# First attention: the projections four batches ahead, and the parts of K read in eight-row transfers

**Trace summary.** The page is one execution under the profiler, slowest core; times in us unless marked ns, Lnnn a source line. Parts: engine busy times, 40 slices in busy tenths (PEclk is TensorE's granted clock), DMA queues, the critical chain, the costliest instruction groups (busy, mean ns, idle before and its releaser), DMA issues. The chain is left out here.

```text
span 1148.3 us, 18519 instructions
## 1 busy us (share of the span) xinstructions
PE 947.4 (83%) x6113; PEld 672.2 (59%) x6135; DVE 748.5 (65%) x1319; ACT 421.8 (37%) x688; POOL 367.3 (32%) x483
## 2 busy tenths in 40 slices
PE   3689779778866659999999999999995467777997
PEld 3255446545544447777777777777774245545775
DVE  6667567667756564788568856885456558875454
ACT  4155446445536213222222222222223134435543
POOL 7444353444414312322222222222227233223000
PEclk9599899889887869999999999999997589999999
DMA  6322322232211110101010101000003889870011
GB/s 181 85 47 60 82 60 67 60 80 56 51 43 42 44 44 1 43 1 44 1 43 0 43 0 43 0 27 13 1 1 111 90 92 99 97 73 3 1 37 37
DMA packets 60617, 54.57 MB, mean 48 GB/s; under 512 B 17166, under 2 KB 58414, under 8 KB 59026
## 3 DMA queue, kind: packets, MB, share of 16 engines
q1 hardware_dynamic: 56674, 51.37, 22.9%
q10 hardware_dynamic: 3888, 2.49, 0.8%
HBM read 30.85 MB, written 9.47 MB: 35 GB/s over the span
## 5 line engine op out<-in xcount | busy, mean ns | idle before, releaser
L656 POOL TENSOR_TENSOR hid_lo<-hid,hid_hi 128x512 fp32r<-128x512 f32 x96 | 126.2, 1315 | 362.3 <-ACT hid_hi L906 362.3
L1071 DVE TENSOR_REDUCE row_max<-psum 128x2 f32<-128x512 f32 x256 | 160.8, 684 | 76.5 <-PE psum L1536 76.0
L1641 PE MATMUL psum<-XT_hi,wgu_hi 128*128 128x512 f32 x384 | 165.8, 432 | 0.0
L839 ACT ACTIVATE probs<-psum 128x1024 f32<-128x1024 f32 x128 | 125.1, 1022 | 106.1 <-PE psum L1564 106.0
L1642 PE MATMUL psum<-XT_lo,wgu_hi 128*128 128x512 f32 x384 | 152.5, 397 | 0.0
L1643 PE MATMUL psum<-XT_hi,wgu_lo 128*128 128x512 f32 x384 | 152.5, 397 | 0.0
L1536 PE MATMUL psum<-Kst,Qst 96*128 96x256 bf16 x512 | 100.4, 310 | 59.5 <-DMA Kst<-st_scratch 56.6
L914 ACT ACTIVATE silu_g<-psum 128x512 f32<-128x512 f32 x96 | 57.6, 600 | 230.5 <-PE psum L1643 230.4
L1300 DVE TENSOR_TENSOR gated<-psum,silu_g 128x512 f32<-128x512 f32 x96 | 66.1, 688 | 91.7 <-PE psum L1643 70.4
L1307 DVE TENSOR_TENSOR hid<-psum,gated 128x512 f32<-128x512 f32 x96 | 66.3, 691 | 60.0 <-PE psum L1728 42.4
L1536 PEld LDWEIGHTS psum<-Kst,Qst 96*128 96x128 bf16 x512 | 48.6, 108 | 90.8 <-issue 40.6
(11 more groups left out here) (289 smaller groups left out, 1725.8 us busy)
## 6 DMA issues: line engine op xcount, KB each, us to landing
st_scratch<-parts SPq DMA_DIRECT2D x16, 384.0 KB, 2.8
Qg<-parts_g SPq DMA_DIRECT2D x48, 128.0 KB, 6.0
Kg<-parts_g SPq DMA_DIRECT2D x48, 128.0 KB, 6.4
Qst<-st_scratch SPq DMA_DIRECT2D x16, 192.0 KB
Kst<-st_scratch SPq DMA_DIRECT2D x16, 192.0 KB
raw_gu<-_L_ffn_gate_up_proj_dram SPq DMA_DIRECT2D x32, 96.0 KB, 2.0
raw_d<-in_L_ffn_down_proj_dram SPq DMA_DIRECT2D x16, 192.0 KB, 2.9
X<-in_x_dram SPq DMA_DIRECT2D x4, 512.0 KB, 4.7
```

Of the source, the lines that this page charges most:

```text
L656: nc.gpsimd.tensor_tensor(hid_lo[:, rs % 3, :], hid[:, rs % 2, :], hid_hi[:, rs % 3, :].bitcast(FP32), ALU.subtract).then_inc(hid_lo_done, 1)
L839: nc.scalar.activation(probs[:, (c // 2) % 2, 2 * (c % 2):2 * (c % 2) + 2, :], pair, ACT.Exp, scale=float(L0_HD) ** -0.5).then_inc(exp_don ...
L1071: nc.vector.tensor_reduce(row_max[:, h, :], front_bank(n + h).rearrange("p (t m) -> p t m", t=2), AX.X, ALU.max).then_inc(front_used, 1)
L1641: mm(out_ap, w_hi_ap, m_hi, start=first, stop=False)
```

**Old kernel.**

| what | value |
|---|---|
| median of three runs | 1154.66 us |
| profiled execution, its own time | 1150.09 us |
| profiled execution, span | 1148.3 us |
| PE busy | 947.4 us (83%) |
| DVE busy | 748.5 us (65%) |
| ACT busy | 421.8 us (37%) |
| POOL busy | 367.3 us (32%) |
| score rows (L1536, PE, 512 matmuls) | 100.4 us, 59.5 us idle before them |

**Task.**

```python
def reference(x, ctx_2048, g_xattn, g_ffn, ...):
    ...
    # first attention, 16 batches; x and ctx are 16 x 128 x 256 (model width 128, 256 positions), 16 heads of width 8
    def _L0_xattn_ref(query, key, value, encoding, Wq, bq, Wk, bk, Wv, bv, Wm, bm):
        ...
        q = proj(Wq, bq, query).reshape(b, HD, H, n)
        k = proj(Wk, bk, key).reshape(b, HD, H, n)
        v = proj(Wv, bv, value).reshape(b, HD, H, n)
        q = jnp.transpose(apply_cached_rotary_emb(encoding, jnp.transpose(q, (0, 2, 3, 1))), (0, 3, 1, 2))
        k = jnp.transpose(apply_cached_rotary_emb(encoding, jnp.transpose(k, (0, 2, 3, 1))), (0, 3, 1, 2))
        scores = jnp.einsum('bdhn,bdhm->bhnm', q, k) / np.float32(np.sqrt(HD))
        prob = jax.nn.softmax(scores, axis=-1)
        x = jnp.einsum('bhnm,bdhm->bdhn', prob, v)
        out = jnp.einsum('oi,bin->bon', Wm, x.reshape(b, d_model, n)) + bm[None, :, None]
        return out
    ...
    # then a mixture of experts (32 experts, top 8), a causal second attention and a gated feed-forward
```

**Change tried.** The projections of Q and K (both the plain and the turned) and their cutting into parts move from three to four batches ahead; V stays at three. Storing the parts and reading them back become two steps: the store of batch b+4 follows its split, and the read of batch b+3 is issued when the scores of batch b are done. The prologue projects and splits a fourth batch. K's stack is read by six transfers of eight rows, each from one contiguous part, in place of three transfers of 24, 16 and 8 rows that repeated one part; Q's three transfers stay. The loop has three turns of three iterations in place of four, and iterations 10 to 15 are written out. Only lines that follow from the new counts are left out below.

```diff
@@ -41,10 +41,12 @@
 
 TERMS = [(0, 0), (1, 0), (2, 0), (0, 1), (1, 1), (0, 2)]
 Q_RUNS = ((0, 0, 3), (3, 0, 2), (5, 0, 1))
-K_RUNS = ((0, 0, 3), (3, 1, 2), (5, 2, 1))
+K_RUNS = tuple((t, j, 1) for t, (i, j) in enumerate(TERMS))
 STACK = 96
 MAXROW = STACK
 FRONT_BANKS = (0, 1, 7)
+AHEAD = 4
+ROWS_FROM = 11
 PER0 = {"unit": 21, "dve": 17, "act": 4}
 TWO_ONES = float(np.array([0x3F803F80], np.uint32).view(np.float32)[0])
 VPAD = 16
...
@@ -54,8 +56,8 @@
 
     rows = [("row", h) for h in range(L0_HEADS)] if b + 1 < B else []
     out = ["out"] if b >= 1 else []
-    a = b + 3 < B
-    return rows + out + (["max"] if b + 1 < B else []) + (["qk", "v", "rot"] if a else [])
+    q, v = b + AHEAD < B, b + 3 < B
+    return rows + out + (["max"] if b + 1 < B else []) + (["qk"] if q else []) + (["v"] if v else []) + (["rot"] if q else [])
 
 
 def front_reader(name):
...
@@ -63,7 +65,7 @@
     return "dve" if name == "out" or name[0] == "row" else "act"
 
 
-PROLOGUE = ["qk", "rot", "v"] * 3 + [("row", h) for h in range(L0_HEADS)] + ["max"]
+PROLOGUE = ["qk", "rot", "v"] * 3 + ["qk", "rot"] + [("row", h) for h in range(L0_HEADS)] + ["max"]
 FRONT = PROLOGUE + [u for b in range(B) for u in front_units(b)] + ["out"]
 FRONT_FIRST = [len(PROLOGUE) + sum(len(front_units(i)) for i in range(b)) for b in range(B + 1)]
 
...
@@ -428,9 +430,16 @@
                 slot = rb % 3
                 hold(sp, split_ready, b + 1)
                 if rb >= 3:
-                    hold(sp, scores_ready, b * 8 - 16)
+                    hold(sp, stack_ready, b * 144 - 288)
+                if rb >= 1:
+                    hold(sp, stack_stored, b * 16)
                 sp.dma_start(st_scratch[slot].rearrange("q i d (h n) -> (d h) (q i) n", n=D),
                              parts[:].rearrange("p q i n -> p (q i) n")).then_inc(stack_stored, 16)
+
+            def unstack(b, rb):
+                slot = rb % 3
+                if rb >= 3:
+                    hold(sp, scores_ready, b * 8 - 16)
                 hold(sp, stack_stored, b * 16 + 16)
                 if rb == 0:
                     sp.wait_ge(stacks_cleared, 1)
...
@@ -439,26 +448,30 @@
                     sp.wait_ge(stacks_cleared, 2)
                     sp.wait_ge(k_later, 1)
                 if rb >= 1:
-                    hold(sp, stack_ready, b * 96)
+                    hold(sp, stack_ready, b * 144)
                 for q, (st, runs) in enumerate(((Qst, Q_RUNS), (Kst, K_RUNS))):
                     for t, i, n in runs:
                         rows = slice(L0_HD * t, L0_HD * (t + n))
-                        part = st_scratch[slot][q, i:i + n] if q == 0 else st_scratch[slot][q, i:i + 1].broadcast_to([n, L0_HD, L0_HEADS * D])
                         sp.dma_start(st[rows, slot, :, :].rearrange("p h n -> p (h n)"),
-                                     part).then_inc(stack_ready, 16)
-
-            stack(0, 0)
-            stack(1, 1)
-            stack(2, 2)
+                                     st_scratch[slot][q, i:i + n].rearrange("i d x -> (i d) x")).then_inc(stack_ready, 16)
+
+            for b in range(3):
+                stack(b, b)
+                unstack(b, b)
+            stack(3, 3)
 
             def iteration(b, rb):
                 if rb + 3 < B:
-                    stack(b + 3, rb + 3)
+                    unstack(b + 3, rb + 3)
+                if rb + AHEAD < B:
+                    stack(b + AHEAD, rb + AHEAD)
 
             iteration(0, 0)
             with sp.Fori(0, TURNS0) as turn:
                 for rb in LOOP0:
                     iteration(turn * 3 + rb, rb)
+            for b in range(10, B):
+                iteration(b, b)
 
 
             sp.wait_ge(front_used, LAST0)
...
@@ -607,20 +620,21 @@
                 rstd_of(4 * i, 4, 4 * i + 4, i)
             split(pool, nc.gpsimd, 2, 2, copied(6), copied(7))
             split_max(0, 0, front_count(len(PROLOGUE) - 2, "dve"))
+            split(pool, nc.gpsimd, 3, 3, copied(9), copied(10))
             rstd_of(12, 4, 16, 3)
 
             def iteration(b, rb):
                 if rb + 1 < B:
                     split_max(b + 1, rb + 1, lift(b, rb, "dve", front_count(unit(rb, ("row", L0_HEADS - 1)), "dve")))
-                if rb + 3 < B:
-                    split(pool, nc.gpsimd, b + 3, rb + 3, lift(b, rb, "act", copied(unit(rb, "qk"))),
+                if rb + AHEAD < B:
+                    split(pool, nc.gpsimd, b + AHEAD, rb + AHEAD, lift(b, rb, "act", copied(unit(rb, "qk"))),
                           lift(b, rb, "act", copied(unit(rb, "rot"))))
 
             iteration(0, 0)
             with pool.Fori(0, TURNS0) as turn:
                 for rb in LOOP0:
                     iteration(turn * 3 + rb, rb)
-            for b in range(13, B):
+            for b in range(10, B):
                 iteration(b, b)
 
 
...
@@ -765,7 +779,7 @@
                 if rb < 3:
                     act.dma_start(CB[:, rb % 3, :], ctx_in[b]).then_inc(ctx_first[rb], 16)
                     return
-                act.wait_ge(front_ready, lift(b - 3, rb - 3, "unit", 3 * (rb - 2) if rb < 6 else FRONT_FIRST[rb - 5]))
+                act.wait_ge(front_ready, 3 if rb == 3 else lift(b - AHEAD, rb - AHEAD, "unit", FRONT_FIRST[max(rb - 5, 0)]))
                 if rb >= 4:
                     act.wait_ge(ctx_loaded, b * 16 - 48)
                 act.dma_start(CB[:, rb % 3, :], ctx_in[b]).then_inc(ctx_loaded, 16)
...
@@ -825,6 +839,11 @@
                 for _ in copy_qk(b, b, (3 * b, 3 * b + 1), 0, 0):
                     pass
                 copy_v(b, b, 3 * b + 2, 0, 0)
+                if b == 0:
+                    load_ctx(3, 3)
+                    normalize(3, 3)
+            for _ in copy_qk(3, 3, (9, 10), 0, 0):
+                pass
             act.wait_ge(w_late, 64)
             nc.scalar.activation(tanh_g[:], tanh_g[:], ACT.Tanh).then_inc(tanh_ready, 1)
             maxima(0, 0, len(PROLOGUE) - 1, 0, 0)
...
@@ -838,18 +857,20 @@
                     pair = psum[:, 2 + 2 * (c % 2):4 + 2 * (c % 2), :]
                     nc.scalar.activation(probs[:, (c // 2) % 2, 2 * (c % 2):2 * (c % 2) + 2, :], pair, ACT.Exp,
                                          scale=float(L0_HD) ** -0.5).then_inc(exp_done, 1)
-                    if c == 1 and rb + 3 < B:
-                        load_ctx(b + 3, rb + 3)
-                        normalize(b + 3, rb + 3)
+                    if c == 1 and rb + AHEAD < B:
+                        load_ctx(b + AHEAD, rb + AHEAD)
+                        normalize(b + AHEAD, rb + AHEAD)
                 if rb + 1 < B:
                     maxima(b + 1, rb + 1, unit(rb, "max"), b, rb)
+                if rb + AHEAD < B:
+                    halves = copy_qk(b + AHEAD, rb + AHEAD, (unit(rb, "qk"), unit(rb, "rot")), b, rb)
+                    next(halves)
                 if rb + 3 < B:
-                    halves = copy_qk(b + 3, rb + 3, (unit(rb, "qk"), unit(rb, "rot")), b, rb)
-                    next(halves)
                     copy_v(b + 3, rb + 3, unit(rb, "v"), b, rb)
+                if rb + AHEAD < B:
                     for _ in halves:
                         pass
-                if 1 <= rb < B - 3:
+                if 1 <= rb < 10:
                     act.wait_ge(stats_new, b)
                     nc.scalar.copy(mv[:, bass.ds(b - 1, 1), :], mv_new[:].unsqueeze(1)).then_inc(stats_ready, 1)
 
...
@@ -1530,7 +1551,7 @@
 
                 slot = rb % 3
                 if h == 0:
-                    pe.wait_ge(stack_ready, b * 96 + 96)
+                    pe.wait_ge(stack_ready, b * 144 + 144)
                 free(b0, rb0, n)
                 for t in range(2):
                     last = mm(front_bank(n)[:, D * t:D * t + D], Qst[0:STACK, slot, h, 128 * t:128 * t + 128],
...
@@ -1585,13 +1606,15 @@
                 for turned in range(2):
                     write_q(3 * b + turned, b, b, turned, 0, 0)
                 write_v(3 * b + 2, b, b, 0, 0)
+            for turned in range(2):
+                write_q(9 + turned, 3, 3, turned, 0, 0)
             pe.wait_ge(prep_dve, 9)
             for c in range(2):
                 last = nc.tensor.transpose(psum[:, 3, 128 * c:128 * c + 128],
                                            Wm_cols[:, c].rearrange("p g s r -> p (g s r)"), ident[:])
             last.then_inc(prep_psum, 1)
             for h in range(L0_HEADS):
-                write_row(h, 9 + h, 0, 0, 0, 0)
+                write_row(h, ROWS_FROM + h, 0, 0, 0, 0)
             write_max(len(PROLOGUE) - 1, 0, 0, 0)
             pe.wait_ge(prep_read, 8)
 
...
@@ -1615,16 +1638,18 @@
                 values(b, rb, 3)
                 if rb + 1 < B:
                     write_max(unit(rb, "max"), b + 1, b, rb)
+                if rb + AHEAD < B:
+                    write_q(unit(rb, "qk"), b + AHEAD, rb + AHEAD, 0, b, rb)
                 if rb + 3 < B:
-                    write_q(unit(rb, "qk"), b + 3, rb + 3, 0, b, rb)
```

(11 more changed lines are left out.)

**Effect.** New time over old: 1.0237, so slower.

The kernel became slower: 1182.58 us, the median of four runs (1179.6 to 1187.41), against 1155.52 us for the kernel before beside it; ratio 1.0237, 95% interval 1.0198 to 1.0276. The profiled execution has a span of 1179.4 us, where it was 1148.3; the one of before, 1150.09 us, was quicker than the median of its kernel, so the spans lie 31.1 us apart and the medians 27.1.

What follows compares the result with a forecast made beforehand. The prediction took TensorE as nearly always busy in the first attention, its stack waits on the path to the end. It summed 1154.7 - 53 + 6 + 4 = 1112 us and expected 1111 us, between 1098 and 1128.

Steps and rivals of the forecast that it cites:

- the waits for the stack and their worth: First attention: all seven TensorE waits for the stack go, 7 x 7.5 = 53 us off the end.
- the room to land: First attention: stack reads, issued some 5 us before the iteration's end, have about 10 us to spare at 11.7 us landing.
- the collision: First attention loop: reads always fall on the maxima's small transfer; 0.3 us more in each of 13 iterations, 4 us.
- strongest rival: First attention: maxima queue behind nine reads, 4 us in 13 iterations; time ends near 1160 us; no own chance, slower 0.05.
- the prologue: Before the first exponentials: GpSimd's fourth split, 8 us, precedes the last rstd; with the maxima's transfer beside it, 6 us.
- the earlier landing of the first stack: Prologue: it balances batch 0's score rows waiting for the copying of the fourth batch's projections; no size given.

**Why the prediction was wrong.**

The forecast was 1111 us, from 1098 to 1128, and faster; the time was 1182.58 us, 2.37% slower.

**The main cause.** The change issues the reads of the next stack, 768 KB, when the scores of a batch are done, about 3.5 us ahead of a 24 KB transfer of row maxima that the next scores cannot start without. The small transfer lands only when the reads have ended, 5.9 to 7.9 us after its issue in place of 2.9. TensorE's waits for it grew from 6.9 us in eight times to 66.3 us in 15 times. With nothing changed but that the reads wait until the maxima have landed, the wait fell from 69.4 to 16.0 us (16 times each, the whole stage), the mean iteration from 22.0 to 16.4 us, and the kernel to 1110.13 us: 72.5 us from the order of two transfers.

**Right: the waits for the stack and their worth.** The forecast took off seven waits at 7.5 us, 53 us. They went. With the reads held back behind the maxima, the stage from the first iteration's store of parts on took 49.7 us less than in the kernel before: 290.5 us (73.28 to 363.82) became 240.9 us (84.80 to 325.69), and the mean iteration became 16.4 us, where the forecast had read 16.5 us from one without a wait.

**Right: the room to land.** The forecast gave the reads about 10 us to spare at 11.7 us of landing, "whatever the eight-row transfers bring". No loop iteration of the changed kernel waited for its stack. Put into the kernel before by themselves, the eight-row reads were a gain, 1147.51 us (ratio 0.9916), since there the stack was late; with the repeating reads put back into the changed kernel, the maxima waited longer, 84.9 us in all, and the kernel took 1200.02 us. The shape of the reads was a help, the time of their issue the loss.

**Wrong, and the step that failed: the price of reads that "now always fall on the small transfer of the maxima".** The forecast saw the collision and gave it 0.3 us in each of 13 iterations, 4 us. It cost 71.6 us of the stage (its end comes at 397.28 us, and at 325.69 us with the reads held until the maxima have landed), 5.5 us in each of 13. The forecast named this very mechanism as its strongest rival, but at 4 us an iteration, which was too little, and gave slower a chance of only 0.05. The only row behind the 0.3 us is the wait for the maxima in the kernel before, 6.9 us in eight times, and it holds no price for the overlap: seven of the eight, 0.2 to 0.6 us each, are iterations in which the reads were over, and the eighth, 3.8 us, is the prologue's, where the maxima were issued just ahead of the reads and not behind them. In the loop iterations where the two did overlap (reads issued at 156.63, maxima at 159.96 us) the score rows were waiting for the stack anyway, until 168.37 us; the scores followed at 169.19 us without a wait of their own, and however late the maxima were, it could not show. A wait that another wait covers shows no price.

The clock adds to each wait. Of the 71.6 us, 53.4 are the shorter waits for the maxima; and for the same 2274 matmuls TensorE was busy 274.4 us in the changed kernel (40 to 397 us) and 253.9 us with the reads held back (40 to 326 us), 20.5 us less. The two together are 2 us more than the whole, since some other waits are that much longer with the reads held back. While TensorE stood still the granted clock fell to 0.50, and four score matmuls after it took 1.03 us in place of 0.61. In the kernel with the reads held back it was 1.00 from 80 to 250 us; in the changed kernel it averaged 0.87 from 80 to 330 us.

**Mis-sized: the prologue.** The forecast gave it 6 us; the first exponentials start at 62.27 us in place of 50.71, 11.6 us later. The two places in the changed kernel's trace, ScalarE's waits from 0 to 80 us (total us, times, longest):

```profile
ACT rope_c L801 <- POOL qk_res L323: 19.0, 2, 14.5
...
ACT probs L858 <- POOL nmr L590: 9.0, 1, 9.0
```

The second is the one that was forecast: the last rstd, a factor of the normalization, stands behind the fourth split on GpSimd, and from the first step on batch 0's maxima to the first exponentials it is now 11.2 us (51.12 to 62.27) in place of 7.7 (43.05 to 50.71), 3.5 us more. The first is behind the later start of the work on those maxima, 8.1 us (43.05 to 51.12); the forecast said that the earlier landing of the first stack would balance it. It did not: the stack landed no earlier (the first score rows start at 32.86 us in place of 32.66), the copies of the fourth batch's projections wait for the third split, and the score rows of batch 0 wait 7.7 us for the banks that these copies free. The third split began later too (36.39 against 30.74 us), since VectorE's statistics had to wait 6.0 us for TensorE's transposes, which now stand behind the fourth batch's projections. This is read from the two traces; no run takes the prologue apart.

**The sum.** From the stage's end: +11.7 us in the prologue (store at 84.96 in place of 73.28), +23.0 us in the eleven iterations that follow (241.6 us in place of 218.7), -1.2 us in the rest, together +33.5 us; 2.4 us came back behind the stage, and the span is 31.1 us longer. In the forecast's terms the same 33.5 us are -49.7 us for the stack (forecast -53), +11.5 us for the prologue, read in the kernel with the reads held back (forecast +6), and +71.6 us for the collision (forecast +4). That kernel's 1110.13 us, so close to the 1111 us of the forecast, is in part luck: the prologue cost more than was forecast, and the collision that was priced at 4 us is not in it.

**What to carry to other kernels.**

Moving a large transfer earlier is not free because it has room to land: look at which small, urgent transfer is issued behind it, and how long that takes when the two overlap. A sum of waits says nothing about an overlap that they do not contain; find the iterations in which it occurs, and ask what else was being waited for there. Where a bulk transfer has room, let it wait for the urgent one to land: here one added wait turned a loss of 2.4% into a gain of 3.8%.

**What the runs showed of the hardware.**

A 24 KB transfer issued from ScalarE's queue 3.5 us after 768 KB of reads from SyncE's queue did not pass them: from its issue to its use it took 7.7 us with eight-row reads and 8.0 us with repeating ones (168.16 to 176.19, issued 3.6 us behind), and 2.9 us alone, though the DMA share of the last 6 us of the overlap was only 0.2 to 0.6, and with repeating reads 0.06 to 0.18. A separate queue gave it no way past. Issued 0.13 us ahead of such reads it took 4.3 us, while they ran on for some 7 us more. Holding the reads back moves the queueing and does not remove it: with the reads held until the maxima had landed, the 128 KB load of the next context, issued from ScalarE's queue 1 to 2 us behind the reads, took 7.1 us to land (median) in place of 2.3 in the changed kernel, but no wait of TensorE for it shows. The Trainium skill, "DMA: Bandwidth & Descriptors", section "Issuing engines are not separate DMA queues", says that transfers from different engines' queues run on the same 16 DMA engines and interleave; the first half is consistent with these numbers, and of an interleaving that would help the small transfer they show nothing.

Spreading the reads over more engines made them little faster: in the stretches shown a DMA share of 0.18 (about three engines, an estimate from the share) moved 71 to 74 GB/s, and in the changed kernel shares of 0.46 and 0.59 (seven to nine) moved 74 and 82. From the issue to the last busy stretch all the reads took some 10 us (160.03 to 170) with eight-row transfers and 11.5 us (164.52 to 176) with repeating ones. Why the wider form moves less for the same share was not tried.
